# One GpSimd queue for weights, w1 and a late array, and a new place for the Toeplitz transfers

## What was changed

x comes in two transfers of 512 KB instead of four of 256 KB, one on SP's queue and one on ScalarE's, there ahead of the parameters. GpSimd issues the first weights before it clears `zero_k`, and no longer waits for the conditioning weights. Its later loads go out in the order step 8, w1, steps 9 to 13, each after the work of steps 0 to 6, and after step 7 one array `late`: residual rows, down scale and identity, 832 KB, which ScalarE issued before as four transfers after step 4. SP issues all Toeplitz transfers once K is in DRAM and the weights of step 11 have landed; before, the first two waited for K alone and the other six for step 13. The channel bound moves from step 3 to 4, the kernel's factors and matmuls from 4 and 6 to 5 and 7, the sums of residual magnitudes from steps 9 and 10 to 12 and 13. `load_toeplitz` on GpSimd is defined and not called. Renamed semaphores and arguments are cut.

```diff
@@ -117,14 +117,15 @@
         x_in = sb("x_in", [P, G, T])
-        xr = sb("x_residual", [P, TILES, T])
+        late_in = sb("late_in", [P, TILES * T + T + P])
+        xr = late_in[:, 0:TILES * T].rearrange("p (a t) -> p a t", a=TILES)
+        down_row, eye_f = late_in[:, TILES * T:(TILES + 1) * T], late_in[:, (TILES + 1) * T:]
 
         act_h = x_flat[:, 0:HBUFS * ROWS].rearrange("p (n r) -> p n r", n=HBUFS)
-        down_row = sb("down_row", [P, T])
 
...
@@ -195,9 +195,9 @@
         s_cw = sem("cond_w_loaded")
-        s_x = [sem(f"x_loaded{n}") for n in range(G)]
+        s_x = [sem(f"x_loaded{n}") for n in range(2)]
         s_par = sem("param_loaded")
-        s_xr = [sem(f"residual_loaded{n}") for n in range(TILES)]
+        s_late = sem("residual_and_scales_loaded")
         s_w1l = sem("w1_loaded")
...
@@ -329,21 +326,16 @@
             sp.dma_start(ints[:, :], int_in).then_inc(s_int, 16)
-            for g in range(G // 2):
-                sp.dma_start(x_in[:, g, :], x_mix[g, :, :]).then_inc(s_x[g], 16)
+            sp.dma_start(x_in[:, 0:G // 2, :].rearrange("p g t -> p (g t)"), x_mix[0, :, :]).then_inc(s_x[0], 16)
             sp.dma_start(const[:, :], consts).then_inc(s_cst, 16)
             sp.dma_start(kpad[:, :, T:KPAD, :].rearrange("r g t i -> (r g) (t i)"), zero_k[:, :]).then_inc(s_kdr, 16)
-
-            sp.wait_ge(s_w[5], 16)
-            sp.dma_start(w1_raw[:, :, :], w1).then_inc(s_w1l, 16)
             sp.wait_ge(s_ksb, 1)
             sp.wait_ge(s_kdr, 32)
+            sp.wait_ge(s_w[NJ - 3], 16)
             for hs in range(NHS):
-                if hs == 1:
-                    sp.wait_ge(s_w[NJ - 1], 16)
                 for r in range(PARTS):
...
@@ -417,29 +409,42 @@
             nc.gpsimd.memset(mix_w[:, :, MIX_COLS:], 0.0).then_inc(s_bd0, 1)
+            pool.dma_start(w_all[:, 0, 0:2, :], weights[0, :, 0:2, :]).then_inc(s_w[0], 16)
             nc.gpsimd.memset(zero_k[:, :], 0.0).then_inc(s_zk, 1)
 
-            pool.wait_ge(s_cw, 16)
-
-            pool.dma_start(w_all[:, 0, 0:2, :], weights[0, :, 0:2, :]).then_inc(s_w[0], 16)
             for j in range(1, LOADED_AHEAD):
                     pool.dma_start(w_all[:, 0, 2, :], weights[0, :, 2, :]).then_inc(s_wd, 16)
+            def load_w1():
+                pool.dma_start(w1_raw[:, :, :], w1).then_inc(s_w1l, 16)
+
+            def load_late():
+                pool.dma_start(late_in[:, :], late).then_inc(s_late, 16)
+
+            def load_toeplitz(hs):
+                pool.wait_ge(s_kdr, 32)
+                for r in range(PARTS):
+                    src = bass.AP(tensor=kpad, offset=(r * NHS + hs) * KPAD * HS, ap=[[HS, P], [1, T * HS]])
+                    pool.dma_start(toep[:, r, hs, :, :].rearrange("p t i -> p (t i)"), src).then_inc(s_toep[hs], 16)
+
+            ahead = [lambda j=j: load_weights(j) for j in range(LOADED_AHEAD, NJ)]
+            loads = {0: (ahead[0],), 1: (load_w1,), 2: (ahead[1],), 3: (ahead[2],), 4: (ahead[3],), 5: (ahead[4],), 6: (ahead[5],),
+                     7: (load_late,)}
             c_by_a()
                     decay_tables(*DECAY_AT[j])
-                if j in LOAD_AT:
-                    load_weights(LOAD_AT[j])
+                for load in loads.get(j, ()):
+                    load()
                 if j == NJ - 3:
                     static_unscale(1)
-                    pool.wait_ge(s_eyel, 16)
+                    pool.wait_ge(s_late, 16)
                     nc.gpsimd.tensor_copy(eye_b[:, :], eye_f[:, :]).then_inc(s_eye, 1)
...
@@ -502,31 +507,23 @@
             def residual_magnitudes(tt):
-                act.wait_ge(s_xr[tt], 16)
+                act.wait_ge(s_late, 16)
                 A(abs_xr[:, tt, :], xr[:, tt, :], ACT.Abs, accum_out=x_sum[:, tt:tt + 1]).then_inc(s_xs, 1)
 
-            def residual_loads():
-                for tt in range(TILES):
-                    own = bass.AP(tensor=x_mix.tensor, offset=tt * HT * T, ap=[[T, HT], [CH * T, B], [1, T]])
-                    act.dma_start(xr[:, tt, :], own).then_inc(s_xr[tt], 16)
-                act.dma_start(eye_f[:, :], eye).then_inc(s_eyel, 16)
-                act.dma_start(down_row[:, :], bass.AP(tensor=down_s.tensor, offset=0, ap=[[0, P], [1, T]])).then_inc(s_ds, 16)
-
             act.dma_start(cond_in[:, :], cond_w).then_inc(s_cw, 16)
+            act.dma_start(x_in[:, G // 2:, :].rearrange("p g t -> p (g t)"), x_mix[1, :, :]).then_inc(s_x[1], 16)
             act.dma_start(param[:, :], params).then_inc(s_par, 16)
-            for g in range(G // 2, G):
-                act.dma_start(x_in[:, g, :], x_mix[g, :, :]).then_inc(s_x[g], 16)
             act.wait_ge(s_pi, 1)
 
-            work_before = {3: (channel_bound,), 6: (kernel_out,)}
+            work_before = {4: (channel_bound,), 7: (kernel_out,)}
             work_before.update({8 + m: (lambda m=m: w1_rounders(m),) for m in range(KT)})
-            side_work = {0: (ssm_half_angle, ssm_turns), 3: (ssm_trig,), 4: (residual_loads,), 6: (lambda: w1_scaled(0, 1),),
+            side_work = {0: (ssm_half_angle, ssm_turns), 3: (ssm_trig,), 6: (lambda: w1_scaled(0, 1),),
                          7: (lambda: w1_scaled(1, 3),), 8: (lambda: w1_scaled(3, 4),),
-                         9: (lambda: residual_magnitudes(0),), 10: (lambda: residual_magnitudes(1),)}
+                         12: (lambda: residual_magnitudes(0),), 13: (lambda: residual_magnitudes(1),)}
             act.wait_ge(s_par, 16)
...
@@ -860,8 +857,8 @@
             side_work = {0: (ssm_angles, ssm_phases, scale_factors, ssm_step_decay_start), 1: (ssm_step_decay, ssm_output_gain),
-                         2: (ssm_reduce,), 3: (ssm_scale, channel_gain), 4: (ssm_factors,), 5: (static_mask,),
-                         6: (kernel_skip, kernel_parts), 7: (lambda: w1_exponents(0),), 12: (residual_bound,)}
+                         2: (ssm_reduce,), 3: (static_mask,), 4: (ssm_scale, channel_gain), 5: (ssm_factors,),
+                         7: (kernel_skip, kernel_parts, lambda: w1_exponents(0))}
             side_work.update({8 + m: (lambda m=m: w1_rounded(m), lambda m=m: w1_exponents(m + 1)) for m in range(KT - 1)})
...
@@ -869,16 +866,17 @@
             last_hidden_low()
+            residual_bound()
 
             last = TILES - 1
-            dve.wait_ge(s_ds, 16)
+            dve.wait_ge(s_late, 16)
 
                                     ).then_inc(s_prod, 1)
-                dve.wait_ge(s_xr[tt], 16)
+                dve.wait_ge(s_late, 16)
                 for n in range(2):
...
@@ -949,7 +947,7 @@
                 for g in range(G):
-                    pe.wait_ge(s_x[g], 16)
+                    pe.wait_ge(s_x[g // 2], 16)
                     pe.wait_ge(s_bd, g + 1)
...
@@ -1059,7 +1057,7 @@
             mix()
-            work_before, side_work = {3: channel_bound, 6: conv_kernel}, {}
+            work_before, side_work = {4: channel_bound, 7: conv_kernel}, {}
             for j in range(NJ):
...
@@ -1086,7 +1084,7 @@
                 down_proj(last, j)
-            pe.wait_ge(s_eyel, 16)
+            pe.wait_ge(s_late, 16)
             pe.wait_ge(s_kev, 2)
...
@@ -1160,16 +1158,16 @@
         arrays = {
-            "x_mix": x.reshape(G, P, T),
+            "x_mix": x.reshape(2, G // 2, P, T).transpose(0, 2, 1, 3).reshape(2, P, G // 2 * T),
             "int_in": np.concatenate([ints[n] for n in INT_COLS], axis=1),
             "params": np.concatenate([small[n] for n in PARAM_COLS], axis=1),
-            "down_s": a["L0_ffn_down_s"].reshape(1, T),
+            "late": np.concatenate([x[:, :H].reshape(B, TILES, HT, T).transpose(2, 0, 1, 3).reshape(P, TILES * T),
+                                    rep(a["L0_ffn_down_s"]), np.eye(P, dtype=np.float32)], axis=1),
             "w1": w1,
-            "eye": np.eye(P, dtype=np.float32),
         }
...
```

More of the change, by code:

```diff
@@ L79, in columns, with build_program @@
         start += size
-def build_program(nc, x_mix, int_in, cond_w, weights, consts, params, down_s, w1, eye, out):
+def build_program(nc, x_mix, int_in, cond_w, weights, consts, params, late, w1, out):
     kpad = nc.dram_tensor("conv_kernel_padded", [PARTS, NHS, KPAD, HS], F16, kind="Internal")
@@ L155, in build_program @@
         out_fine_small = spare[:, T:2 * T].bitcast(BF16).rearrange("p (a t) -> p a t", a=TILES)
-        eye_f = sb("eye_f", [P, P])
         eye_b = sb("eye_b", [P, P], BF16)
@@ L217, in build_program @@
         s_hlo = sem("hidden_lo_ready")
-        s_ds = sem("down_scale_loaded")
         s_acc = sem("accumulator_done")
@@ L251, in build_program @@
         s_x1 = sem("x1_ready")
-        s_eyel = sem("eye_loaded")
         s_eye = sem("eye_ready")
@@ L322, in build_program @@
         LOADED_AHEAD = 8
-        LOAD_AT = {0: 8, 1: 9, 2: 10, 3: 11, 4: 12, 5: 13}
         WARM_START, WARM_CONV = 61, 12
```

## The computation

```python
W = weights[condition]                                   # 64 x 32 x 32, chosen by batch
c = einsum('bct,bcd->bdt', x, W)                         # x is 64 x 32 x 512
hidden = silu(c @ gate_w.T) * (c @ up_w.T)               # 1792 wide; *_w = integers * scales
x = x + hidden @ down_w.T
K = 2 * einsum('hn,hnl->hl', Ct, exp(dtA * arange(512))).real
y = causal_conv(x, K) + x * D[:, None]                   # by FFT in the reference
y = y * (arange(512) < length[:, None])
q_in, q_w = fp8(y / input_scale), fp8(w / weight_scale)
out = (q_in * input_scale) @ (q_w * weight_scale).T
x = x + fp8(out / output_scale) * output_scale
```

## Where the time went without the edit

| | before |
|---|---|
| time, median of 2 runs | 87.45 us (86.96 to 87.94) |
| the profiled execution's time | 85.15 us |
| its span, slowest core (core 4) | 83.2 us (cores 80.7 to 83.2) |
| PE, PEld, DVE busy | 84%, 76%, 71% |
| ACT, POOL busy | 39%, 36% |
| moved | 19.06 MB, mean 229 GB/s |
| chain that ended last | PE 45%, DMA 30%, DVE 12% |

### Profiler output for the unedited kernel

The page is one execution under the profiler, slowest core; times in us unless marked ns, Lnnn a source line. Parts: engine busy times, 40 slices in busy tenths (PEclk is TensorE's granted clock), DMA queues, the critical chain, the costliest instruction groups (busy, mean ns, idle before and its releaser), DMA issues.

```text
span 83.2 us, 1931 instructions; the slowest of 8 cores (80.7 to 83.2 us)
## 1 busy us (share of the span) xinstructions
PE 69.7 (84%) x715; PEld 62.9 (76%) x715; DVE 58.8 (71%) x190; ACT 32.6 (39%) x83; POOL 29.6 (36%) x59
## 2 busy tenths in 40 slices
PE   5995999499399965999923999999999999999820
PEld 5994989398299855997903999798887998988610
DVE  0399883989899994484889259874573869964770
ACT  0700054543048222768943325532214432448420
POOL 5199220574669560554304002487004106000000
PEclk9999999999999999999998589999999999999998
DMA  0699999999999999989799616618999900000043
GB/s 8 126 222 313 324 301 317 343 340 356 363 346 337 309 355 330 321 275 335 256 294 342 242 64 258 280 35 236 325 227 357 355 16 8 0 0 0 0 150 102
DMA packets 5769, 19.06 MB, mean 229 GB/s; under 512 B 1144, under 2 KB 1664, under 8 KB 5632
## 3 DMA queue, kind: packets, MB, share of 16 engines
q0 software_dynamic: 2160, 11.01, 40.1%
q1 hardware_dynamic: 2320, 6.25, 24.5%
q10 hardware_dynamic: 1280, 1.69, 7.3%
HBM read 18.38 MB, written 0.57 MB: 228 GB/s over the span
## 4 chain that ended last, share of the span: by engine, by line
PE 45%; DMA 30%; DVE 12%; POOL 3%; ACT 3%; issue 2%; SPq 1%; DVEq 0%; ACTq 0%
DMA ffn_weights<-weights 22%; PE acc L978 11%; PE ps_gate L964 8%; DMA x_in<-x_mix 8%; PE ps_up L964 6%; PE ps_gate L1031 4%; PE ps_up L1031 4%; PE acc L1045 3%; PE ps_misc L1045 3%; PE acc L955 2%; DVE x_in L604 2%; PE ps_misc L955 2%; POOL ffn_weights L366 1%; DVE exp_poly L680 1%; POOL decay L381 1%
## 5 line engine op out<-in xcount | busy, mean ns | idle before, releaser
L366 POOL TENSOR_TENSOR ffn_weights<-x_in,ffn_weights 128x256 fp32r<-128x256 f32 x13 | 10.8, 832 | 20.8 <-ACT ffn_weights L463 20.8
L978 PE MATMUL acc<-ffn_weights 128*128 128x512 f32 x56 | 15.4, 399 | 0.1
L964 PE MATMUL ps_gate<-y_hi,ffn_weights 128*128 128x256 f32 x56 | 10.3, 306 | 4.1 <-DMA ffn_weights<-weights 4.1
L964 PEld LDWEIGHTS ps_gate<-y_hi,ffn_weights 128*128 128x128 f32 x56 | 8.4, 195 | 7.0 <-DMA ffn_weights<-weights 6.1
L604 DVE SCALAR_TENSOR_TENSOR x_in<-ps_up,param,x_in 128x256 f32<-128x256 f32 x14 | 6.7, 480 | 7.6 <-ACT x_in L459 4.5
L463 ACT ACTIVATE ffn_weights<-x_in 128x256 fp32r<-128x256 f32 x14 | 5.8, 417 | 13.9 <-DVE x_in L604 13.9
L978 PEld LDWEIGHTS acc<-ffn_weights 128*128 128x128 f32 x56 | 9.7, 191 | 1.5 <-issue 0.2
L964 PE MATMUL ps_up<-y_hi,ffn_weights 128*128 128x256 f32 x56 | 9.3, 290 | 0.0
L964 PE MATMUL ps_gate<-y_lo,ffn_weights 128*128 128x256 f32 x56 | 9.2, 289 | 0.0
L964 PE MATMUL ps_up<-y_lo,ffn_weights 128*128 128x256 f32 x56 | 9.2, 289 | 0.0
L459 ACT ACTIVATE x_in<-ps_gate,param 128x256 f32<-128x256 f32 x14 | 6.5, 462 | 7.0 <-PE ps_gate L964 4.0
(11 more groups left out here) (174 smaller groups left out, 123.2 us busy)
## 6 DMA issues: line engine op xcount, KB each, us to landing
ffn_weights<-weights POOLq DMA_DIRECT2D x13, 768.0 KB, 17.9
toep<-conv_kernel_padded SPq DMA_DIRECT2D x8, 512.0 KB, 8.0
w_raw<-w SPq DMA_DIRECT2D x1, 1024.0 KB, 12.2
x_in<-x_mix SPq DMA_DIRECT2D x2, 256.0 KB, 5.2
x_in<-x_mix ACTq DMA_DIRECT2D x2, 256.0 KB, 7.0
ffn_weights<-weights POOLq DMA_DIRECT2D x1, 512.0 KB, 7.1
x_residual<-x_mix ACTq DMA_DIRECT2D x2, 256.0 KB
ffn_weights<-weights POOLq DMA_DIRECT2D x1, 256.0 KB, 9.7
```

The source lines that it names most:

```text
L366: nc.gpsimd.tensor_tensor(h_lo[:, j, :], act_h[:, j % HBUFS, :], h_hi[:, j, :].bitcast(F32), ALU.subtract).then_inc(s_hlo, 1)
L964: last = M(ps[:, 0:ROWS], w[:, j, k, :], (y_hi, y_lo)[part][:, k, :], start=(part == 0 and k == 0), stop=(part == 1 and k == KT - 1))
L978: last = M(acc[tt][:, :], h[:, j, tile_cols(tt)], down_w[:, j, :], start=(j == 0 and part == 0), stop=(j == NJ - 1 and part == 1))
```

## Forecast, written ahead of the run

Load order and speed were taken to bound the kernel up to step 13. Loads about 4.2 us sooner (2.7 and perhaps 1.5), at most 4.6, were taken as 3.4: 87.45 - 3.4 = 84.05, predicted 84.0 us, range 81.5 to 87.2.

## On the chip

New time over old: 1.0292, so slower.

| | before | after |
|---|---|---|
| median | 86.99 us (84.84 to 88.49, 10 runs) | 87.63 us (87.05 to 89.5, 11 runs) |
| profiled execution | 85.15 us | 87.39 us |
| spans of the cores | 80.7 to 83.2, mean 81.89 us | 83.0 to 85.4, mean 84.46 us |

The kernel after is slower: the ratio of the comparable runs is 1.0292, 95% interval 1.0205 to 1.0379. The ratio sets nine runs after, 87.56 us on the mean, against only the two fastest of ten before, 84.84 and 85.32 us; over all runs the medians differ by 0.7%. That the forecast gain did not come is clear, the size of the loss is less so.

A forecast was written before the change was run, and what follows sets the result against it.

The forecast's parts named there:

- forecast gain: Whole kernel: 3.4 us expected, from 87.45 to 84.05 us; chance of faster by over 2% 0.68.
- That the first weights no longer wait was taken to win perhaps 1.5 us: Kernel start: weights skip the conditioning matrix's 2.08 us wait on GpSimd; slots at 126 and 222 GB/s, perhaps 1.5 us won.
- The entry of x was allowed to cost a little: Kernel start: x may lose a little against the earlier weights, so 3.4 us was taken.
- 4.2 us sooner: Loads up to step 13: come about 4.2 us sooner, against 4.6 us at most from the stall.
- The order and speed of the loads were taken to set the time up to step 13: Projections up to step 13: load order and speed set the time; TensorE arriving earlier only meets the same loads.
- the later loads, for which 2.7 were counted: Before step 10's weights: 0.85 MB moved behind step 13, at some 310 GB/s about 2.7 us.
- The stall at step 10: TensorE at step 10: 2.95 us wait for weights plus 1.64 us slower step, worth 4.6 us.
- The rival: Steps 12, 13: Toeplitz traffic halves weights' rate, landing 5 us later, ScalarE 1 us more; about 89.5 us; slower over 2%: 0.12.

## Looking back

### Why the prediction was wrong

It said 84.0 us (81.5 to 87.2) and faster; the kernel took 87.63 us and was slower, by 2.9% in the comparable runs and by 0.7% in the medians of all.

**Main cause.** The first weights were issued at 1.30 us instead of 3.80 and shared the DMA engines with x and the parameters, which the first step needs; the parameters had also been moved behind x. The parameters landed 10.2 us after issue instead of 4.4 (slowest cores), VectorE stood 4.2 us for them, and its first hidden product, that of step 0, started at 17.61 us instead of 13.75 on the mean of the eight cores (profiled executions). From there to the sum of tile 0 it took 42.60 us instead of 44.09, and from that to the end 24.25 instead of 24.05: 3.86 us lost, 1.49 given back, 0.20 lost. On another chip, where the kernel before took 86.81 us, the changed kernel with the first weights waiting again took 86.05 us, with the parameters ahead of x as well 84.20; with the parameters ahead of x but the weights still early 89.95. Holding the weights back is worth 5.75 us with the parameters ahead of x; the order is worth 1.85 us with the weights held.

The early weights delay the first product in every pair of runs, the parameters' place does not. Its start in us, mean of eight cores, one traced execution each, on three chips (x in four transfers: the kernel before and its variants; in two: the kernel after and its variants):

| first weights | parameters | x in four | x in two |
|---|---|---|---|
| held | ahead of x | 13.75 | 14.69 |
| held | behind x | 15.93 | 15.96 |
| early | ahead of x | 19.04 | 19.16 |
| early | behind x | 20.77 | 17.61 |

Early weights cost 4.5 to 5.3 us in three of the pairs and 1.65 in the fourth. With them early and x in two, the parameters' place behind x is even the better one (17.61 against 19.16); with x in four it is the worse. So the parameters are what VectorE waits for in the changed kernel, and not by themselves the cause. Of its 3.86 us of later entry, 1.65 go when the weights are held, 1.27 more when the parameters are ahead of x again, and 0.94 stay.

**That the first weights no longer wait was taken to win perhaps 1.5 us.** This step failed, and in sign. The prediction took the poorly filled slots at the start for room. The windows of 2 us say otherwise, first before (core 4), then after (core 3). Behind each window stand its length, the busy us of PE, PEld, DVE, ACT and POOL with their instructions, the granted clock, the DMA share and GB/s.

```profile
2.00:4.00 2.00, 2.00 (x22) 2.00 (x20) 0.57 (x3) 1.34 (x2) 0.20 (x1) 1.00 0.61 105
4.00:6.00 2.00, 2.00 (x36) 2.00 (x35) 1.93 (x7) 0.14 (x1) 2.00 (x4) 1.00 1.07 230
6.00:8.00 2.00, 1.05 (x10) 0.85 (x8) 1.86 (x9) 0.00 (x0) 2.00 (x5) 1.00 0.96 300
```

```profile
2.00:4.00 2.00, 2.00 (x22) 2.00 (x20) 0.64 (x3) 1.49 (x2) 2.00 (x6) 1.00 0.64 103
4.00:6.00 2.00, 2.00 (x33) 2.00 (x32) 1.93 (x7) 0.00 (x0) 2.00 (x5) 1.00 0.89 221
6.00:8.00 2.00, 0.29 (x6) 0.11 (x2) 1.61 (x6) 0.00 (x0) 0.76 (x2) 1.00 0.89 324
```

105, 230 and 300 GB/s became 103, 221 and 324, and over the first 8 us the mean core moved 1.39 MB instead of 1.34: the early issue moved hardly more bytes, it mostly changed whose they were. Nor did the weights themselves land sooner. Issue to landing of the first 512 KB, before and after:

```profile
ffn_weights<-weights POOLq DMA_DIRECT2D x1, 512.0 KB, 7.1
```

```profile
ffn_weights<-weights POOLq DMA_DIRECT2D x1, 512.0 KB, 10.1
```

They landed 3.80 + 7.1 = 10.9 us after the start before and 1.30 + 10.1 = 11.4 after; on the mean of eight cores 11.15 and 11.09. The last weights of the steps landed at 47.2 us on the mean with the first ones early, and at 47.3 with the old entry: what was won is 0.1 us. The Trainium skill, DMA: Bandwidth & Descriptors, section "Issuing engines are not separate DMA queues", states that transfers issued by ScalarE, SyncE or GpSimd run on the same 16 DMA engines and interleave. The traces agree: holding back GpSimd's transfers alone brought ScalarE's half of x from 12.6 us to 8.4.

**The entry of x was allowed to cost a little.** The term was there and mis-sized: 0.8 us were set aside (4.2 us sooner, 3.4 taken), the entry cost 3.86 us. The parameters' new place, visible in the diff, was not in the sum at all.

**The order and speed of the loads were taken to set the time up to step 13.** Only partly. The loads did come sooner as forecast: step 13's weights landed at 47.2 us instead of 51.5 on the mean of the cores, 4.4 us sooner against the 4.2 forecast. Nearly all of it, 4.3 us, came from the later loads, for which 2.7 were counted. The stall at step 10 was real on the slowest core, and TensorE has no wait for weights on any core after. But it was priced at 4.6 us, and the steps became only 1.49 us shorter on the mean, from 45.58 to 42.70 us between the slowest cores. In steps 8 to 11 VectorE rounds w1 with a round trip to ScalarE in each. VectorE after, core 3, from one product to the next:

```profile
43.50 0.48 DVE L601 SCALAR_TENSOR_TENSOR x_in<-ps_up,param,x_in 128x256 f32<-128x256 f32 x1
44.29 0.69 DVE L813 SCALAR_TENSOR_TENSOR w_raw<-w_exp,w_raw 128x512 f32<-128x512 f32 x1 [0.30 <-ACT w_exp L507]
45.01 1.11 DVE L814 SCALAR_TENSOR_TENSOR w_q<-w_exp,w_raw 128x512 bf16<-128x512 f32 x1
46.05 0.41 DVE L806 TENSOR_SCALAR w_raw<-w_raw 128x512 f32<-128x512 f32 x1
46.50 0.43 DVE L807 TENSOR_SCALAR w_exp<-w_raw 128x512 int32<-128x512 int32 x1
46.84 0.48 DVE L601 SCALAR_TENSOR_TENSOR x_in<-ps_up,param,x_in 128x256 f32<-128x256 f32 x1
```

A step takes 46.84 - 43.50 = 3.34 us there, while TensorE needs 2.34. The kernel before had the same pace where no load disturbed it, as the products on its core 1 show:

```profile
44.03 0.48 DVE L604 SCALAR_TENSOR_TENSOR x_in<-ps_up,param,x_in 128x256 f32<-128x256 f32 x1
...
47.36 0.48 DVE L604 SCALAR_TENSOR_TENSOR x_in<-ps_up,param,x_in 128x256 f32<-128x256 f32 x1
...
50.70 0.48 DVE L604 SCALAR_TENSOR_TENSOR x_in<-ps_up,param,x_in 128x256 f32<-128x256 f32 x1
```

So the stall at step 10 overlapped with this chain and, as these rows have it, only its excess counted. In the changed kernel and in its three variants the stretch from first product to tile 0's sum is 42.5 to 43.2 us on every core, whenever it starts, so each us of late entry is a us at the end.

**The rival.** It was feared that the Toeplitz transfers beside the last weights would slow them by 5 us. The two never met. SP's queue was held by the landing of the convolution kernel in DRAM and issued its first Toeplitz transfer between 48.3 and 51.9 us by core; step 13's weights had landed between 45.4 and 48.0. So the fear was not tested. TensorE has no wait for weights, and the tail is 24.25 us against 24.05. The kernel came out slower, but not in this way.

**What was right.** The new order of the loads removes the stall, and the rest of the change does not cost: with the parameters ahead of x and the first weights held, the changed kernel took 84.20 us beside 86.81, and no core waits for weights after step 3, though on the slowest core TensorE comes to step 10 at 41.95 us, as early as before (42.07, where it then waited). A late entry removes the stall too, so the kernel after alone does not show this: the kernel before with only its first weights early (first product at 19.04 us) has no wait for weights either, while with only its parameters late (15.93 us) six cores still wait. From the first product to tile 0's sum the changed kernel with the old entry took 42.63 us instead of 44.09, while the first product still came at 14.69 instead of 13.75. That leaves a mean span of 81.41 us against 81.89, 0.5 us of the 2.6. The profiled execution of the kernel before took only 85.15 us, less than any of its runs on the chip of the comparison, so the traces cannot say where the rest comes from; that stays open.

### What to carry to other kernels

Issue early what the first step needs and hold the bulk back until it has landed: an idle slot of a bandwidth line at the start is not free room. When moving a small load behind a large one, ask which engine's program stands behind it, here VectorE's. Price a stall by what the other engines' chains allow once it is gone, not by its length.

### What the runs showed of the hardware

- A transfer of 43.5 KB took 4.4 us from issue to landing ahead of x with the weights held, 10.2 us behind x with them early, and up to 13.8 us in the kernel before with both. The 26.5 KB of constants behind x on SP's queue likewise took 10.0 us instead of 6.3. These small transfers suffered as much as large ones. The Trainium skill, DMA: Bandwidth & Descriptors, section "Queues, rings and completion order", states that each engine takes turns between queues packet by packet. That would make a queue of small packets slow beside one of large packets; no run here isolates this.
- How x is cut matters to its neighbour: the parameters, issued ahead of ScalarE's x, landed 4.4 us after issue with x in four transfers, with the weights held or early, and 6.6 and 6.9 us with x in two (slowest cores). It can go the other way: issued behind x with the weights early, they took 12.6 us with x in four and 9.8 with x in two (means of the cores). No run changed the cut of x and nothing else, but the other differences of these kernels lie behind the entry.
- With x behind the parameters and the weights early, ScalarE's half of x landed 12.6 us after issue, SP's in 6.8, though both were issued within 1 us and are equally large.
- A wait of TensorE can cost twice: with the parameters ahead of x and the weights early, its groups of four in the mixing took 1.06 us instead of 0.61 after 4.27 us without work, and the mean granted clock was 0.64 of 2.4 GHz from 12 to 14 us and 0.50 from 14 to 16 us, that is 1.2 GHz while these groups ran.
